# Adjacency loads cut behind whole units in the last body lap and the tail, and the item projection moved behind the second unit

## What was changed

In lap 3 (15 units of 1,250 words) the chunks were five of 1.8 units, then six of one unit; they become nine of 2, 2, 1, 2, 2, 1, 2, 2 and 1 units. In the tail every unit had a chunk of its own; now the eight units of the first range and the first four of the second range are loaded by twos. A border is the end of the unit rounded up to a multiple of 64 words, so a chunk ends a little inside the unit that follows. For groups 4 to 16 of the body, TensorE computes the next `h` behind the second unit of the group and not ahead of the first; VectorE adds its bias behind the group's last unit, and `h_split` and `h_rest` follow behind the second unit of the next group (behind the first tail unit for the last of them).

```diff
--- before.py
+++ after.py
@@ -60,7 +60,8 @@
 TAIL_UNIT = 2
-LAST_BODY_LAP_CUTS = [1.8, 1.8, 1.8, 1.8, 1.8, 1, 1, 1, 1, 1, 1]
+LAST_BODY_LAP_CUTS = [2, 2, 1, 2, 2, 1, 2, 2, 1]
+TAIL_CUTS = [2] * 4 + [2] * 2 + [1] * 12
@@ -113,6 +114,22 @@
     return cuts
+def cut_behind_units(lap, counts):
+    units = [u for u in UNITS if u.lap == lap]
+    assert sum(counts) == len(units)
+    cuts, at, n = [], 0, 0
+    for count in counts:
+        n += count
+        end = units[n - 1].at + units[n - 1].words
+        border = end if n == len(units) else -(-end // LINE) * LINE
+        cuts.append((at, border - at))
+        at = border
+    return cuts
 def lay_out_chunks():
     chunks, dram = [], 0
@@ -129,15 +146,11 @@
         if lap == 0:
             cuts = cut(0, end, [1280, 1280, PIECE])
         elif lap == TAIL_LAP - 1:
-            cuts = cut(0, end, [round(units * ROWS) for units in LAST_BODY_LAP_CUTS])
+            cuts = cut_behind_units(lap, LAST_BODY_LAP_CUTS)
         elif lap < TAIL_LAP:
             cuts = cut(0, end, [PIECE])
         else:
-            cuts, at = [], 0
-            for _, rows in RANGES:
-                n = rows * TAIL_GROUPS * GROUP_BLOCKS
-                cuts += cut(at, at + n, [TAIL_UNIT * rows])
-                at += n
+            cuts = cut_behind_units(lap, TAIL_CUTS)
         for at, words in cuts:
             add(lap, at, words, P)
     return chunks, dram
@@ -198,6 +211,12 @@
 H_FIRST = 2
 H_IN = [[2], [3], [4, 5], [6, 7]] + [[c + TAIL_GROUPS] for c in range(4, BODY)]
 assert [g for gs in H_IN for g in gs] == list(range(H_FIRST, len(GROUPS)))
+LATE_H = 4
+H_UNIT = 1
+assert all(GROUPS[c][1] > H_UNIT for c in range(LATE_H, BODY))
 def stage_of_piece(i):
@@ -484,10 +503,14 @@
             for g in range(H_FIRST):
                 h_of(g)
             for c in range(BODY):
-                for g in H_IN[c]:
-                    h_of(g)
-                for u in GROUP_UNITS[c]:
+                if c < LATE_H:
+                    for g in H_IN[c]:
+                        h_of(g)
+                for n, u in enumerate(GROUP_UNITS[c]):
                     sum_unit(u)
+                    if c >= LATE_H and n == H_UNIT:
+                        for g in H_IN[c]:
+                            h_of(g)
                 if c == X_GROUP:
                     x_term()
             for u in TAIL_UNITS:
@@ -559,12 +582,19 @@
             for c in range(BODY):
                 for n, u in enumerate(GROUP_UNITS[c]):
                     split(u)
-                    if n == 0:
+                    if n == 0 and c < LATE_H:
                         for g in H_IN[c][:-1]:
                             h_split(g)
-                h_split(H_IN[c][-1])
+                    if n == H_UNIT and c > LATE_H:
+                        for g in H_IN[c - 1]:
+                            h_split(g)
+                if c < LATE_H:
+                    h_split(H_IN[c][-1])
             for u in TAIL_UNITS:
                 split(u)
+                if u == TAIL_UNITS[0]:
+                    for g in H_IN[BODY - 1]:
+                        h_split(g)
                 if u == LAST_UNIT[0] + NORM_END:
                     spread_first()
             deviation(1)
@@ -676,12 +706,19 @@
             for c in range(BODY):
                 for n, u in enumerate(GROUP_UNITS[c]):
                     rest(u)
-                    if n == 0:
+                    if n == 0 and c < LATE_H:
                         for g in H_IN[c][:-1]:
                             h_add(g)
                             h_rest(g)
                         h_add(H_IN[c][-1])
-                h_rest(H_IN[c][-1])
+                    if n == H_UNIT and c > LATE_H:
+                        for g in H_IN[c - 1]:
+                            h_rest(g)
+                if c < LATE_H:
+                    h_rest(H_IN[c][-1])
+                else:
+                    for g in H_IN[c]:
+                        h_add(g)
                 if c == X_GROUP:
                     dve.wait_ge(consts_ready, 1)
```

## The program it belongs to

```python
def ref(user_feat, item_feat, adj, W_item, b_item, W_user, b_user):
    h = item_feat @ W_item.T + b_item            # 10000 x 128
    b = user_feat @ W_user.T + b_user            # 10000 x 128
    return jax.nn.relu(adj @ h + b)              # adj: 10000 x 10000, float32
x = layernorm(x + ref(x, item_feat, adj, W_item, b_item, W_user, b_user), axis=-1)
```

## Baseline

| | |
|---|---|
| time, median of 3 runs | 186.19 us (185.81 to 186.72) |
| the profiled execution: its own time | 184.45 us |
| its span, slowest core (all cores 181.6 to 182.4) | 182.4 us |
| TensorE matmul busy | 167.7 us, 92% of the span |
| VectorE busy | 142.8 us, 78% |
| ScalarE busy | 111.6 us, 61% |
| HBM read | 55.96 MB; 310 GB/s over the span, reads and writes |
| chain of work that ended last | DMA 47%, TensorE 43%, VectorE 4%, ScalarE 3% |

### Its profile

How to read it: one execution, slowest core, us unless ns; L and a number is a source line. 1 busy time by engine, 2 the same in 40 slices (tenths; PEclk the granted TensorE clock), 3 DMA queues, 4 the chain that set the end, 5 groups by cost and what they waited for, 6 DMA issues and landing times.

```text
span 182.4 us, 2401 instructions; the slowest of 8 cores (181.6 to 182.4 us)
## 1 busy us (share of the span) xinstructions
PE 167.7 (92%) x894; PEld 141.1 (77%) x894; DVE 142.8 (78%) x158; ACT 111.6 (61%) x126; POOL 1.1 (1%) x8
## 2 busy tenths in 40 slices
PE   5388999999999999999989999979999999999980
PEld 1277979797788888898868886868788888887970
DVE  0168697978597989788779886786997997789983
ACT  3047392838484767477375936392986766779813
POOL 2000000000000000000000000000000000000000
PEclk9996999999999999999999999999999999999996
DMA  5999999999999999999999999999999999999503
GB/s 180 285 297 346 325 349 331 345 340 341 341 345 340 340 367 328 320 314 323 355 349 335 346 345 317 342 341 328 321 341 343 336 299 330 318 361 341 157 0 84
DMA packets 12739, 56.75 MB, mean 311 GB/s; under 512 B 1350, under 2 KB 2856, under 8 KB 8888
## 3 DMA queue, kind: packets, MB, share of 16 engines
q1 hardware_dynamic: 12312, 56.27, 92.6%
q10 hardware_dynamic: 416, 0.33, 0.7%
HBM read 55.96 MB, written 0.64 MB: 310 GB/s over the span
## 4 chain that ended last, share of the span: by engine, by line
DMA 47%; PE 43%; DVE 4%; ACT 3%; issue 1%; ACTq 0%; SPq 0%; DVEq 0%
DMA raw<-adj_t 43%; PE acc L444 37%; PE ps_h L423 4%; DMA items<-item_t 3%; ACT adj_hi L521 3%; DVE adj_lo L606 2%; PE acc L456 1%; DVE h_sum L590 1%; PE ps_y L465 0%; ACT o L548 0%; DVE y L615 0%; PE ps_y L476 0%; DVE o L663 0%; ACTq L551 0%; ACT h_hi L510 0%
## 5 line engine op out<-in xcount | busy, mean ns | idle before, releaser
L521 ACT CAST adj_hi<-raw 128x1250 fp32r<-128x1250 f32 (+4 forms) x87 | 97.1, 1141 | 46.1 <-DMA raw<-adj_t 45.9
L606 DVE TENSOR_TENSOR adj_lo<-raw,adj_hi 128x1250 fp32r<-128x1250 f32 (+4 forms) x87 | 113.4, 1336 | 15.2 <-ACT adj_hi L521 15.1
L444 PE MATMUL acc<-adj_hi,h_lo 128*128 128x496 f32 (+3 forms) x237 | 62.0, 365 | 4.1 <-ACT adj_hi L521 4.0
L444 PE MATMUL acc<-adj_lo,h_hi 128*128 128x496 f32 (+3 forms) x237 | 60.9, 360 | 0.3
L444 PE MATMUL acc<-adj_hi,h_hi 128*128 128x496 f32 (+3 forms) x237 | 59.8, 355 | 0.0
L444 PEld LDWEIGHTS acc<-adj_hi,h_lo 128*128 128x128 f32 (+1 forms) x237 | 40.0, 192 | 11.6 <-issue 5.1
L444 PEld LDWEIGHTS acc<-adj_lo,h_hi 128*128 128x128 f32 (+1 forms) x237 | 40.0, 191 | 8.9 <-DVE adj_lo L606 3.4
L444 PEld LDWEIGHTS acc<-adj_hi,h_hi 128*128 128x128 f32 (+1 forms) x237 | 40.2, 191 | 6.0
L590 DVE TENSOR_TENSOR h_sum<-ps_h,item_side 128x512 f32<-128x512 f32 (+2 forms) x21 | 13.8, 657 | 16.0 <-PE ps_h L423 15.9
L423 PE MATMUL ps_h<-item_side,items 128*128 128x128 f32 (+1 forms) x158 | 22.2, 289 | 4.0 <-DMA items<-item_t 4.0
L423 PEld LDWEIGHTS ps_h<-item_side,items 128*128 128x128 f32 (+1 forms) x158 | 20.3, 201 | 6.1 <-issue 5.5
(11 more groups left out here) (30 smaller groups left out, 12.2 us busy)
## 6 DMA issues: line engine op xcount, KB each, us to landing
raw<-adj_t SPq DMA_DIRECT2D x25, 1024.0 KB, 25.7
raw<-adj_t SPq DMA_DIRECT2D x5, 1125.0 KB, 28.6
items<-item_t SPq DMA_DIRECT2D x8, 512.0 KB, 25.5
raw<-adj_t SPq DMA_DIRECT2D x8, 498.0 KB, 19.3
raw<-adj_t SPq DMA_DIRECT2D x8, 496.0 KB, 18.6
raw<-adj_t SPq DMA_DIRECT2D x6, 625.0 KB, 27.6
raw<-adj_t SPq DMA_DIRECT2D x8, 256.0 KB, 14.1
raw<-adj_t SPq DMA_DIRECT2D x2, 784.0 KB, 28.5
```

Source lines behind the costliest of these rows:

```text
L444: last = nc.tensor.matmul(acc[s][:, 0:rows], weights[0:unit.parts, h_slot, unit.b0 + b, :], moving[0:unit.parts, at:at + rows], start=not ...
L521: nc.scalar.copy(split_of(adj_hi, u), raw_of(UNITS[u])).then_inc(hi_ready, 1)
L606: nc.vector.tensor_tensor(split_of(adj_lo, u), raw_of(UNITS[u]), split_of(adj_hi, u).bitcast(FP32), ALU.subtract).then_inc(lo_ready, 1)
```

## On the chip

Slower: a run takes 0.72% more time than it did.

The changed kernel takes 187.59 us (median of 10 runs, 187.01 to 189.24), the kernel before 186.19 us (median of 10 runs): a ratio of 1.0072, 95% interval 1.0048 to 1.0095. It is slower by 0.7%, or 1.4 us between the medians, outside the range that was given, and slower where the forecast was faster. A few executions were longer than the others of their kernel (one of the ten of the kernel before took 197.54 us); they are left out of all ratios, and the one profile of such an execution (both new cuts with h in its old place, 188.49 us against a median of 186.51 us) is not read. The profiled execution of the changed kernel took 187.58 us, near its median.

The account below looks back on a forecast made before the run. The prediction took loads to bound the kernel until about 128 us, then TensorE's gapless matmul work. 186.19 minus 0.6 us for an earlier landing, with pair stalls and faster loading even and h nothing, gave 185.6 us, range 184.4 to 187.0.

Parts of the forecast that it names:

- the count of what the pairs add: At the tail's ninth unit, the first of a pair waits for the second: 0.35 us of new TensorE stall.
- faster loading: From 140 to 160 us, loads 3% faster over 12 us give back 0.4 us, counted even with the 0.35 us stall.
- The end is that start plus fixed matmul work: From TensorE's start at 128.24 us, on the last body lap's sixth unit, to its sums' end: no gap, fixed work.
- The 0.6 us at the start of that work: Last body lap, sixth unit: its chunk lands earlier, 0.35 us by the new border and about 0.25 us by faster loading.
- Moving h counts as nothing: Body groups: VectorE is freed of a wait per group, but earlier release of raw buys no bandwidth; counted as nothing.
- The prediction's own way to the slower side: Loads no faster, three pairs each stall TensorE 0.35 us, earlier start lost: about 187.2 us; slower by over 0.5%: 0.18.

## Looking back

### Why the prediction was wrong

The prediction forecast 185.6 us and the time is 187.59 us.

**The main cause is the wait of a pair's first unit for the second one's data, in the tail.** Putting the tail's chunks back to one unit each, with the rest of the change kept, brought the ratio to the kernel before from 1.0072 to 1.0004, and pairing the tail's chunks alone in the kernel before cost 1.0072. Loading the first range by fours cost 1.0182, or 3.4 us. The landing times had given 3.3 us ahead of that run, but the parts fell otherwise (2.6 us and not 2.3 us at the first four, 0.4 us and not 1.0 us at the second, and 0.4 us behind a fall of the clock that was not foreseen), so that the sum came this near is in part luck.

**The step that failed is the count of what the pairs add.** The prediction put it at 0.35 us, at the ninth unit of the tail alone, and set it even with faster loading, so that nothing remained. The runs showed a cost of 0.7%, about 1.3 us, for the pairs alone. At the ninth unit the size was near: with the pairs alone TensorE lost 0.3 us there. But it lost 0.2 us each at the first and the fifth unit and 0.3 us at the seventh as well, about 1.0 us in all four against 0.1 us before. The count looked at one pair of six and at one core. It also left out VectorE's half: `adj_lo`, which VectorE makes behind ScalarE's `adj_hi`, brings a second wait in the same unit (with the lap's cuts put back, 0.49 us for `adj_hi` and then 0.42 us for `adj_lo` at the ninth). And it left out the 0.14 us from the end of ScalarE's split to TensorE's start, with which its own figures give 0.48 us. The faster loading came (339 GB/s from 140 to 160 us against 326, mean of the cores), but in the kernel before TensorE lost only 0.1 us at these units, so faster data had next to nothing to give back.

How close it was can be seen in the kernel before, at the ninth unit of the tail on the slowest core:

```profile
156.52 1.02 ACT L521 CAST adj_hi<-raw 128x992 fp32r<-128x992 f32 x1 [0.89 <-DMA raw<-adj_t]
```

The split ends at 157.54 us and TensorE starts the unit at 158.46 us. Less the 0.14 us in between, the room is 0.78 us; in the mean of the cores it is 0.94 us at the seventh unit and 0.64 us at the ninth. The data of the ninth and the tenth unit land 1.5 us apart (155.99 and 157.50 us). Whoever waits for a neighbour there loses time.

**"The end is that start plus fixed matmul work" failed too.** The chain of the kernel before ran through TensorE without a gap from 128 us on, but that says only that no wait ended last there, not by how much. The room was under one microsecond at the first units of two later pairs, and the changed kernel's chain has its last load at 156.5 us.

**The 0.6 us at the start of that work came with the lap's cuts alone and not in the changed kernel.** The prediction counted on an earlier landing of the chunk that the sixth unit of the last body lap waits for. With the lap's cuts alone it landed 14.63 us behind the last chunk of the lap before and not 15.24 us, 0.6 us earlier. But the same longer chunks moved a piece of `items`, the input of `h`, 1.3 MB back in the load queue; it landed at 139.8 us instead of 136.7, TensorE lost about 1.0 us for it, and the ratio was 1.0038. The prediction did not see this. With h moved as well that wait is gone, but so is most of the gain: the chunk landed 15.07 us behind with the tail's chunks put back, and 15.67 us in the changed kernel, where TensorE started the sixth unit at 128.69 us and not at 127.67 us (means of the cores, one execution each). Why the loads of this stretch take longer with h moved stays open. From the sixth to the last unit of that lap TensorE then takes 17.94 us against 17.49 us, so 0.45 us more go to waits inside the lap, and with single chunks in the tail the ratio is 1.0004: of the lap's gain nothing is left.

**Moving h counts as nothing: right alone, incomplete in the change.** Alone it is 0.9991 (0.9974 to 1.0009). In the whole change it takes away the wait for `items`, because TensorE then needs that piece behind the second unit, at about 144 us.

**The prediction's own way to the slower side came nearest.** It gave 187.2 us if three pairs each stalled TensorE by 0.35 us and the earlier start was lost. The stalls at several pairs and the lost start came; its other condition, that the loads get no faster, did not hold.

**Three things stay open.** The tail's pairs with h moved but the lap as before cost 0.36% (0.10 to 0.63), the whole change 0.72% (0.48 to 0.95). The intervals overlap; the lengths on TensorE suggest that the rest is the lap's 0.45 us, which single chunks in the tail give back and paired ones do not, but this was argued from one execution each and not shown. In the changed kernel's profile 1.0 of the 1.7 us by which the sums end later than in the kernel before is there when the sixth unit of the last body lap starts; that execution of the kernel before was a short one (184.45 us), so how much of this belongs to the change is not shown. And the whole change with a chunk for every unit is still 0.33% (0.10 to 0.55) slower than the kernel before. That run keeps the borders on multiples of 64 words, which putting the tail's chunks back takes away with the pairs, so what these borders alone cost is not shown either.

The Trainium skill, "DMA: Bandwidth & Descriptors", section "Bandwidth", advises to "Batch DMAs to ≥1 MiB for ≥75% of peak", by a table of loads issued from GpSimd; here SyncE issues them. This case agrees with it loosely: from 140 to 160 us the runs with chunks of 1 MB in the tail moved 336 to 339 GB/s and those with 0.5 MB 326 to 336 (means of the cores). It shows that a kernel can lose by such a batch. The Trainium skill, "Perfetto Trace Analysis", section "DMA Optimizations", says that splitting DMAs may let some work start sooner, and names the case of idle DMA engines. Here they are full (a share of 0.99 and 1.00 from 120 to 160 us), and putting the tail's 1 MB chunks back to 0.5 MB still brought the ratio from 1.0072 to 1.0004, since it is the consumer that starts sooner.

### What to carry to other kernels

Before chunks are made larger, compare for every chunk, not for one, the room between a unit's split and its use with the distance of two landings; the smallest room decides, and in a chain of engines the last one has less of it than the first (here about 0.5 us behind VectorE's `adj_lo` against 0.64 us behind ScalarE's `adj_hi`, at the ninth unit of the tail in the kernel before). A chain that runs through one engine without a gap says which wait ended last, not how far the others were behind. And when loads share a queue, a new size of one stream moves every other stream in it: look up where the small pieces stand after the cut, and when they are needed.

### What the runs showed of the hardware that was not expected

With the tail's first range loaded by fours, TensorE idled 2.47 us before the first unit of the tail on the slowest core. Its granted clock then fell, after it had begun to work again. Stretches of that core, with the granted clock in the third column from the end:

```profile
147.00:149.70 2.70, 0.28 (x2) 0.00 (x0) 0.05 (x1) 1.11 (x2) 0.00 (x0) 1.00 1.01 371
149.70:151.00 1.30, 1.24 (x5) 0.78 (x5) 1.30 (x2) 1.30 (x2) 0.00 (x0) 0.96 0.98 342
151.00:152.00 1.00, 1.00 (x3) 0.83 (x4) 1.00 (x2) 1.00 (x2) 0.00 (x0) 0.50 0.93 310
152.00:154.00 2.00, 2.00 (x7) 1.58 (x6) 2.00 (x2) 0.39 (x1) 0.00 (x0) 0.50 0.94 337
154.00:156.00 2.00, 2.00 (x10) 1.68 (x9) 0.81 (x2) 1.71 (x2) 0.00 (x0) 0.92 1.01 345
```

The clock is full (2.4 GHz) through the idle time and half (1.2 GHz) from 151 to 154 us. The second unit of the tail took 2.47 us there, from 151.89 to 154.36 us, against 1.36 us for its neighbours at full clock: on this core the wait was paid a second time. The clock fell so on four of the eight cores, where the first two units of the tail took 4.2 to 4.6 us together; on the other four it stayed full and they took 3.1 us. The idle time ahead of them had been 1.9 to 2.5 us on the four and 1.1 to 2.0 us on the others, so its length alone does not tell the two apart.
